# Two moves of waits and small matmuls in a linear-attention phase: all coefficient matmuls after the q·k loop, and the output projection begun before its last input chunk

**Trace summary.** One profiled execution on the slowest core, in us unless ns is written; L12 is line 12 of the kernel. 1 busy time (PEld: TensorE's weight loads), 2 busy tenths in 40 slices (PEclk: granted clock), 3 DMA queues, 4 the chain that ended last, 5 costly groups with the idle time before them and its releaser, 6 DMA issues.

```text
span 3070.6 us, 58068 instructions; the slowest of 8 cores (3059.3 to 3070.6 us)
## 1 busy us (share of the span) xinstructions
PE 2654.9 (86%) x22240; PEld 2091.3 (68%) x22240; DVE 898.7 (29%) x1920; ACT 525.9 (17%) x1201; POOL 1203.6 (39%) x1059
## 2 busy tenths in 40 slices
PE   0029979998899979998899978999799988999799
PEld 0008758886688847886588856887578865888567
DVE  0012342224421352224432144122522244222530
ACT  0011231113211121112211031111211123111310
POOL 1015205660365405562155503553055611555045
PEclk9999989999899989999899998999899999999999
DMA  9970230104101140103201041011402032010500
GB/s 149 180 179 1 83 111 28 56 1 138 56 29 56 41 150 4 72 13 102 92 28 56 1 155 39 28 56 56 138 15 70 1 110 83 28 43 2 171 22 28
DMA packets 48316, 205.21 MB, mean 67 GB/s; under 512 B 6040, under 2 KB 6040, under 8 KB 42928
## 3 DMA queue, kind: packets, MB, share of 16 engines
q1 hardware_dynamic: 43920, 176.20, 17.2%
q0 software_dynamic: 4128, 25.30, 5.3%
HBM read 201.61 MB, written 25.17 MB: 74 GB/s over the span
## 4 chain that ended last, share of the span: by engine, by line
PE 80%; DVE 6%; DMA 6%; issue 3%; ACT 2%; DVEq 1%; POOL 1%; another core or an unknown queue 0%; ACTq 0%; SPq 0%; POOLq 0%
PE P L436 60%; PE P L580 4%; PE P L503 3%; PE P L620 3%; PE P L518 2%; DMA Wexp<-w_exp 2%; DMA Wab<-w_attn 2%; PE P L252 2%; PE P L224 1%; DVEq L118 1%; DMA w_attn_bf<-Wab 1%; PE P L320 1%; PE P L397 1%; PE P L595 1%; POOL yecA L426 1%
## 5 line engine op out<-in xcount | busy, mean ns | idle before, releaser
L426 POOL TENSOR_TENSOR yecA<-SAA,SCA 128x512 bf16<-128x512 bf16 x512 | 595.4, 1167 | 1317.3 <-ACT SCA L401 907.7
L436 PE MATMUL P<-yecA,Wexp 128*128 128x256 bf16 x8192 | 954.3, 276 | 16.8 <-POOL yecA L426 14.9
L436 PE MATMUL P<-yecB,Wexp 128*128 128x256 bf16 x8192 | 921.1, 273 | 0.0
L436 PEld LDWEIGHTS P<-yecA,Wexp 128*128 128x128 bf16 x8192 | 794.0, 99 | 158.0 <-issue 56.8
L436 PEld LDWEIGHTS P<-yecB,Wexp 128*128 128x128 bf16 x8192 | 790.2, 98 | 118.0 <-issue 27.4
L426 POOL TENSOR_TENSOR yecB<-SAB,SCB 128x512 bf16<-128x512 bf16 x512 | 592.3, 1161 | 373.3 <-PE P L436 367.8
L454 DVE TENSOR_TENSOR XT<-XT,P 128x512 f32<-128x512 f32 x128 | 79.4, 682 | 571.7 <-PE P L436 571.7
L224 PE MATMUL P<-SAA,onescol 128*1 128x256 bf16 x192 | 25.8, 278 | 206.7 <-DVE SAA L211 206.1
L224 PEld LDWEIGHTS P<-SAA,onescol 128*1 128x1 bf16 x192 | 14.5, 84 | 216.1 <-issue 212.3
L503 PE MATMUL P<-SAB,Wab 128*128 128x256 bf16 x512 | 74.1, 293 | 49.7 <-DVE SAB L302 34.3
L580 PE MATMUL P<-SAB,Wab 128*128 128x256 bf16 x512 | 94.2, 346 | 23.2 <-DVE SCB L604 23.0
(11 more groups left out here) (133 smaller groups left out, 2004.0 us busy)
## 6 DMA issues: line engine op xcount, KB each, us to landing
Wab<-w_attn_bf SPq DMA_DIRECT2D x256, 512.0 KB, 4.0
Wexp<-w_exp POOLq DMA_DIRECT2D x8, 2048.0 KB, 49.6
XT<-x_in SPq DMA_DIRECT2D x16, 1024.0 KB, 5.2
x_out<-XT SPq DMA_DIRECT2D x16, 1024.0 KB, 4.3
Wab<-w_attn POOLq DMA_DIRECT2D x16, 512.0 KB, 11.5
w_attn_bf<-Wab SPq DMA_DIRECT2D x16, 512.0 KB, 9.0
id<-c_id POOLq DMA_DIRECT2D x1, 32.0 KB, 2.7
IND<-c_ind POOLq DMA_DIRECT2D x1, 32.0 KB, 2.3
```

Of the source, the lines that this page charges most:

```text
L426: yd = inc("gp", lambda g, _c=c0, _e=e, _p=pp: g.tensor_mul(yec[:, _p * 2 * T:(_p + 1) * 2 * T].rearrange("p (h n) -> p h n", h=2), sa[:, ...
L436: fn = lambda tt, _e=e, _c=c, _dj=dj, _p=pp, _h=half, _bk=bank, _lo=lo: tt.matmul(_bk[:, _lo:_lo + T], Wexp[:, ((_e * NCH + _c) * D + _dj ...
```

**Timings so far.**

| | before |
|---|---|
| median of 4 runs | 3070.3 us (3065.37 to 3247.94) |
| profiled execution | 3072.11 us, span 3070.6 us on the slowest core |
| spans of the cores | 3059.3 to 3070.6 us |
| TensorE matmul busy (PE) | 2654.9 us, 86% of the span |
| VectorE (DVE), ScalarE (ACT), GpSimd (POOL) busy | 898.7, 525.9, 1203.6 us |
| chain that ended last | PE 80%, DVE 6%, DMA 6%, issue 3%, ACT 2% |
| of it L436 (FFN), L580 (V), L503 (q), L620 (output), L518 (k) | 60%, 4%, 3%, 3%, 2% |
| mean granted TensorE clock of the slowest core | 0.966 |

**Computes.**

```python
def attn(x, Wq, bq, Wk, bk, Wv, bv, Wo, bo):       # 16 heads of 64
    q = exp(-0.5 * (x @ Wq + bq)**2)
    k = exp(-0.5 * (x @ Wk + bk)**2)
    v = x @ Wv + bv
    coeff = sum(q * k, axis=head_dim, keepdims=True)
    return (coeff * v) @ Wo + bo

def ffn(x, gate_w, expert_w):                       # 8 experts, top 2
    w_full = softmax over the two largest of x @ gate_w.T, 0 elsewhere
    return einsum('ne,ned->nd', w_full, einsum('nc,edc->ned', x, expert_w))

x = x + 0.5 * ffn(layernorm(x))
x = x + attn(layernorm(x))
x = x + 0.5 * ffn(layernorm(x))
```

**Modification.** The IND matmuls of chunks 0 to 5, which stood in the loop over the weight blocks, two at the end of each of its last three rounds, now stand with those of chunks 6 and 7 behind the loop, after the wait for the last q*k product. The output projection waited for the last V evacuation (`vevac[7]`) before its first matmul; it now waits there for the one before, and for the last just before the matmul that reads chunk 7.

```diff
@@ attn_phase, end of the loop over j2 @@
             blk_free[kb] = C["pe"]
             load_for(pos[kb] + NWB)
-            if j2 >= 1:
-                wait("pe", "ve", qk_done[2 * j2 - 1])
-                for c in (2 * j2 - 2, 2 * j2 - 1):
-                    op("pe", lambda tt, _c=c: tt.matmul(
-                        B2[0:16, 0:T], IND[:, _c * 16:(_c + 1) * 16], sc[:, _c * T:(_c + 1) * T],
-                        start=(_c == 0), stop=False))
         wait("pe", "ve", qk_done[7])
         coeff_done = None
-        for c in (6, 7):
+        for c in range(NCH):
             fn = lambda tt, _c=c: tt.matmul(
                 B2[0:16, 0:T], IND[:, _c * 16:(_c + 1) * 16], sc[:, _c * T:(_c + 1) * T],
-                start=False, stop=(_c == 7))
-            if c == 7:
+                start=(_c == 0), stop=(_c == NCH - 1))
+            if c == NCH - 1:
                 coeff_done = inc("pe", fn, "pe")
             else:
                 op("pe", fn)
@@ attn_phase, output projection @@
         oevac = {}
-        wait("pe", "ve", vevac[7])
         for dj in range(8):
...
             if dj >= 2:
                 wait("pe", "ve", oevac[dj - 2])
             for c in range(NCH):
+                if dj == 0 and c == 0:
+                    wait("pe", "ve", vevac[6])
+                if dj == 0 and c == NCH - 1:
+                    wait("pe", "ve", vevac[7])
                 fn = lambda tt, _c=c, _dj=dj, _i=pos[b], _bk=bank: tt.matmul(
                     _bk[:, 0:T], lhs(_i, _c, _dj), sc[:, _c * T:(_c + 1) * T],
                     start=(_c == 0), stop=(_c == NCH - 1))
```

**Effect.** The kernel needs nearly the same time, 0.45% less.

| | before | after |
|---|---|---|
| median | 3069.35 us (10 runs) | 3054.98 us (7 runs, 3052.76 to 3057.01) |
| ratio | | 0.9955, 95% interval 0.9944 to 0.9966 |
| spans of the cores in the profiled run | 3059.3 to 3070.6 us | 3044.4 to 3052.8 us |
| granted clock of the cores | 0.966 to 0.973 | 0.975 to 0.977 |

The account below looks back on a forecast made before the run. TensorE was taken to set the pace in a core's 16 attention phases, broken by waits for evacuations. Output projection -12.3, IND matmuls +7 and clock +2 gave -3.3 us: 3067 us, range 3057 to 3080.

Parts of the forecast that it names:

- the half-clock stretch behind the q·k loop: After the q·k loop, TensorE's clock is halved for a while, eight matmuls taking 1.89 instead of 1.03 us; 2 us added.
- The failing step: Behind the q·k loop: later matmuls make the moved work good if the slow stretch ends at the same moment, otherwise +2 us.
- The output projection begun early: End of V: seven matmuls move into the gap before the last evacuation, 0.77 us a phase, 12.3 us gained.
- The IND matmuls: Six moved behind the last q*k product cost 0.44 us a phase, 7 us in all, half of four taken as hidden.
- The strongest way to the other side: Six IND matmuls at half clock before the first V evacuation: 20.5 us, loop returns 3.5, time 3075 us; slower given 0.23.

**Why the prediction was wrong.**

- **The main cause of the 14 us is TensorE's clock, and the forecast had it with the wrong sign.** It added 2 us for the half-clock stretch behind the q·k loop. In fact the V sections of stream A, whose code the change leaves alone, had 12.0 us at half clock instead of 28.4 us a core, those of B 64.3 instead of 74.2 us, and the FFN sections of A 32.4 instead of 35.7 us; together these sections became 12 us shorter, of 15.5 us on the mean of the cores. The two edits by themselves sum to -3.5 us, where the forecast had -5.3 us. That -3.5 us lies next to the forecast total of -3.3 us is chance: the forecast had the edits 1.8 us too good and added 2 us for the clock.
- **The failing step** is "if the slow stretch ends at the same moment, the later matmuls make it good, otherwise it adds some 2 us over the kernel". It took the slow stretch behind the q·k loop, read in one phase, as something that every phase has, and asked only how much the change adds to it. In one execution of the kernel before, the same V section of one core lasted 12.2 us at a granted clock of 1.00 and 13.5 to 15.3 us at 0.90 to 0.77, eight phases with the same instructions. One row of the clock by phase would have shown what stood to be won: A's V sections had 28.4 us at half clock and took 110.0 us, where eight at full clock take 8 x 12.2 = 98 us.
- **It goes by when the section comes.** With the code of the kernel before and only 12 extra matmuls per pair in an FFN phase, 10.5 us of work, the kernel took 0.9998 of its time (0.9985 to 1.001), and A's V sections went from 28.4 to 10.8 us of half clock. On the new kernel 16 such matmuls took them from 12.0 to 4.7 us. With the output edit alone, two cores with the same instructions took 2811.8 and 2831.4 us from their first FFN matmul on, in one execution. In eight profiled runs, with and without each edit and the extra matmuls, the clock changes only at the instants of one regular raster. Where in it the idle stretch behind the q·k loop begins decides: with 0 at one instant and 1 at the next, all 106 of A's V sections with a place from 0.50 to 0.85 kept full clock, and all 244 with one from 0.95 over the next instant to 0.40 did not, in both orders of the instructions. Before, 51 of 64 sections began in the slow range, after the change 36. So most of what A's V gained was luck: by an estimate over all places the order of before has 16.6 us at half clock and that of after 10.5 us, and so some 10 of the 16.4 us come from where the sections happened to begin and some 6 from the new order. This agrees with the Trainium skill, page "TensorE: Matmul & The Clock Gate", section "What's actually happening", which says that the window in which the chip looks at TensorE's activity is free-running and doesn't start with the kernel. In the kernel before, the place in the raster at a core's first instruction was anything from 0.03 to 0.89. How the chip chooses the clock at such an instant, no run here isolates.
- **The output projection begun early** was right: 12.3 us forecast, 13.3 us measured by sections. The first wait cost nothing, seven matmuls filled the gap, and the idle time ahead of the projection went from 21.8 to 5.9 us in 16 phases.
- **The IND matmuls** were mis-sized: 7 us forecast, 9.8 us measured. Half of the four matmuls moved out of the loop were taken as hidden behind waits for ScalarE. All six of a phase cost their full time behind the loop (6 x 0.11 us x 16 = 10.6 us), another 1.3 us went to the clock, which in A was halved during them in some phases, and only some 2 us came back from the loop, as its waits grew in their place (from 0.35 to 0.67 us in the phase read). This edit alone made the kernel slower by 0.19% (0.06 to 0.33%).
- **The strongest way to the other side**, 20.5 us for these matmuls at half clock, did not come about. From the first of the eight to the first V matmul it took 0.97 us at full clock and 1.80 us at half; in B all 64 sections had 0.97 us, and in A the mean was 1.16 us.
- **In B half-clock time is cheap.** It fell by 9.9 us in B's V sections and brought 2.7 us, since TensorE waits there for VectorE's evacuations in any case: in one execution of the kernel before, a core with 92.2 us of half clock in B's V waited 23.0 us for them, and one with 64.9 us waited 27.0 us. In A 16.4 us brought 7.2.
- **Open:** how much of the 14 us would last under other timings. The new kernel was ahead by 14 us without extra matmuls, by about 12 us (5 to 20) with 6 per pair in both, and by an estimated 7 us (1 to 12) with 12; the last two intervals are too wide to tell a lasting 14 from the 3.5 us of the direct terms or from something between. In B's V the half-clock time of the new kernel was 64.3, 64.0 and 63.9 us with 0, 6 and 16 extra matmuls, so there it did not go by the padding, and why it is below the 74.2 us of before stays open. The output edit alone may be the best of all (mean over cores 17.5 us shorter), but its time is not settled: 0.9983 of the time before, 0.994 to 1.0026.

**What to carry to other kernels.**

Read the granted clock phase by phase before pricing a change of a fraction of a per cent: where identical phases differ in clock, add that spread to the range on both sides, and expect any edit that moves work in time to draw from it anew. To learn what an edit is worth in itself, split the span into sections and compare those whose code is unchanged, or pad both kernels with the same harmless work and see whether their distance stays; with the six to nine runs of each kernel here such a distance was known only to 6 or 7 us. Here small matmuls that stood in a loop ahead of a wait for another engine were mostly free; gathered behind the loop, right after a wait that did not shrink, they cost their full time.

**What the runs showed of the hardware.**

More work cost next to nothing: 96 more matmuls of 0.11 us per core, on a TensorE that has the chain for 80% of the span, left the time at 0.9998 of before (0.9985 to 1.001). A's V sections had 17.6 us less at half clock and were 7.8 us shorter, and B's were 2.4 us shorter. Idle stretches of only 1.9 to 2.2 us behind the q·k loop had matmuls at half clock behind them in some phases and not in others, with the same instructions; where the idle stretch began in the raster of instants at which the clock changes told which (106 of 106 sections without, 244 of 244 with). And two cores of one launch, with the same instructions, differed by 20 us from their first FFN matmul to the last, at granted clocks of 0.964 and 0.971.
